# Transposing the feed-forward activations in 32x32 blocks on VectorE with plain DMAs of the blocks, in a fused attention and feed-forward layer

### What does this kernel compute?

```python
def _act_quant(x):
    scale = 127.0 / jnp.clip(jnp.max(jnp.abs(x), axis=-1, keepdims=True), 1e-05)
    return jnp.clip(jnp.round(x * scale), -128.0, 127.0) / scale
...
def _L0_ffn_ref(x, w_gate, w_up, w_down):   # w_gate, w_up: 4096 x 1024; w_down: 1024 x 4096
    gate = jax.nn.silu(_bitlinear(x, w_gate))
    up = _bitlinear(x, w_up)
    return _bitlinear(gate * up, w_down)
...
x = x + _layernorm(_L0_attn_ref(_layernorm(x), L0_attn_wqkv, L0_attn_wo))
x = x + _layernorm(_L0_ffn_ref(_layernorm(x), L0_ffn_w_gate, L0_ffn_w_up, L0_ffn_w_down))
```

### Which lines change?

VectorE turns each 32x32 block of xq and hq in place of the DMA transposes and writes the blocks interleaved (element step 8 for xqs, 32 for hqs). Plain DMAs of 32 partitions then move the blocks: sixteen of 16 KB for a tile's xqT, sixteen of 64 KB for its hqT. The stationary operand is read with a step of 8 or 32 bf16 elements, and the host reorders the weight rows to match. The quantised quarter of h goes through xq, which front3 uses too; front3's wait for the last tile's xqT moves to its start.

```diff
@@ buffers
-    zb = sbuf(esC, "zb", [128, 1024], F32)
+    esZ = ExitStack()
+    zb = sbuf(esZ, "zb", [128, 1024], F32)
+    esZ.close()
+    xqs = sbuf(esC, "xqs", [128, 2048], BF16)
...
-    hq = sbuf(esC, "hq", [128, 4096], BF16)
+    hqs = sbuf(esC, "hqs", [128, 4096], BF16)
@@ program_sync
-                e.dma_start_transpose(
-                    bass.AP(xqT, (j % 2) * 1024,
-                            [[2048, 128], [128, 8], [1, 128]]),
-                    xq[:]).then_inc(d_xqT, 16)
+                for a in range(4):
+                    for b in range(4):
+                        o = (j % 2) * 1024 + a * 256
+                        e.dma_start(xqT[b * 32:b * 32 + 32, o:o + 256],
+                                    xqs[a * 32:a * 32 + 32, b * 256:b * 256 + 256]
+                                    ).then_inc(d_xqT, 16)
...
-                    e.dma_start_transpose(
-                        bass.AP(hqT, (i % 2) * 4096 + qh * 1024,
-                                [[8192, 128], [128, 8], [1, 128]]),
-                        hq[:, qh * 1024:(qh + 1) * 1024]).then_inc(d_hqT, 16)
+                    for a in range(4):
+                        o = (i % 2) * 4096 + a * 1024
+                        e.dma_start(hqT[qh * 32:qh * 32 + 32, o:o + 1024],
+                                    hqs[a * 32:a * 32 + 32,
+                                        qh * 1024:(qh + 1) * 1024]
+                                    ).then_inc(d_hqT, 16)
@@ program_vector, front3
             e.wait_ge(g_r2, j + 1)
+            if j > 0:
+                e.wait_ge(d_xqT, 256 * j)
...
-            if j > 0:
-                e.wait_ge(d_xqT, 16 * j)
-            e.drain()
-            e.tensor_scalar(xq[:], zb[:], MAGIC, None,
-                            ALU.subtract).then_inc(v_xq, 1)
+            e.drain()
+            e.tensor_scalar(xq[:], zb[:], MAGIC, None, ALU.subtract)
+            e.drain()
+            for b in range(4):
+                t = e.transpose(
+                    bass.AP(xqs, b * 256, [[2048, 128], [1, 8], [8, 32]]),
+                    xq[:, b * 256:b * 256 + 256])
+            t.then_inc(v_xq, 1)
+            e.drain()
@@ program_vector, h_quant
             for qh in range(4):
                 e.wait_ge(s_qt, 4 * i + qh + 1)
-                e.tensor_scalar(hq[:, qh * 1024:(qh + 1) * 1024],
-                                hbuf[:, qh * 1024:(qh + 1) * 1024],
-                                MAGIC, None, ALU.subtract).then_inc(v_hq, 1)
-            e.drain()
+                e.tensor_scalar(xq[:], hbuf[:, qh * 1024:(qh + 1) * 1024],
+                                MAGIC, None, ALU.subtract)
+                e.drain()
+                e.transpose(
+                    bass.AP(hqs, qh * 1024, [[4096, 128], [1, 32], [32, 32]]),
+                    xq[:]).then_inc(v_hq, 1)
+                e.drain()
@@ program_tensor, gate_up and down
-                        xo = (ti % 2) * 1024 + k * 128
+                        xo = (ti % 2) * 1024 + k
...
-                            xqT[:, xo:xo + 128],
+                            bass.AP(xqT, xo, [[2048, 128], [8, 128]]),
...
-                    ho = (ti % 2) * 4096 + ic * 128
+                    ho = (ti % 2) * 4096 + ic
...
-                        dp[:, ni * 512:(ni + 1) * 512], hqT[:, ho:ho + 128],
+                        dp[:, ni * 512:(ni + 1) * 512],
+                        bass.AP(hqT, ho, [[8192, 128], [32, 128]]),
@@ host
+    def by_blocks(w):
+        n = w.shape[0] // 128
+        return np.ascontiguousarray(
+            w.reshape(4, n, 32, -1).transpose(1, 0, 2, 3).reshape(w.shape))
+    wg, wu, wd = by_blocks(wg), by_blocks(wu), by_blocks(wd)
```

More of the change, by code:

```diff
@@ L1124, in h_quant @@
             if i > 0:
-                e.wait_ge(d_hqT, 64 * i)
+                e.wait_ge(d_hqT, 256 * i)
             for qh in range(4):
                 e.wait_ge(s_qt, 4 * i + qh + 1)
-                e.tensor_scalar(hq[:, qh * 1024:(qh + 1) * 1024],
-                                hbuf[:, qh * 1024:(qh + 1) * 1024],
-                                MAGIC, None, ALU.subtract).then_inc(v_hq, 1)
-            e.drain()
+                e.tensor_scalar(xq[:], hbuf[:, qh * 1024:(qh + 1) * 1024],
[5 more added lines that the diff above has]
+                e.drain()
         front1(0)
@@ L1344, in gate_up @@
         def gate_up(ti):
-            e.wait_ge(d_xqT, 16 * (ti + 1))
+            e.wait_ge(d_xqT, 256 * (ti + 1))
             for c in range(8):
@@ L1360, in down @@
         def down(ti):
-            e.wait_ge(d_hqT, 64 * (ti + 1))
+            e.wait_ge(d_hqT, 256 * (ti + 1))
             if ti > 0:
```

### What did one profiled run look like?

One profiled execution on the slowest core, in us unless ns is written; L12 is line 12 of the kernel. 1 busy time (PEld: TensorE's weight loads), 2 busy tenths in 40 slices (PEclk: granted clock), 3 DMA queues, 4 the chain that ended last, 5 costly groups with the idle time before them and its releaser, 6 DMA issues.

```text
span 2127.9 us, 37321 instructions; the slowest of 8 cores (2107.9 to 2127.9 us)
## 1 busy us (share of the span) xinstructions
PE 1872.2 (88%) x9856; PEld 924.3 (43%) x9856; DVE 1500.3 (71%) x2558; ACT 996.6 (47%) x1847; POOL 670.9 (32%) x1079
## 2 busy tenths in 40 slices
PE   1599999589899889899999996699999999999997
PEld 0255555234454444444454442244444444444443
DVE  4478887699898789889999980465556665555553
ACT  1034432357788778888787776031122212221221
POOL 1200010045575665666666667100000000000000
PEclk9799999799999999999999998799999999999999
DMA  9477872633646444553424224222222222232111
GB/s 220 128 229 239 250 231 100 115 109 115 155 140 148 134 130 139 145 134 118 109 87 124 74 61 100 74 49 65 51 50 63 52 57 58 50 70 50 35 35 50
DMA packets 212361, 230.97 MB, mean 109 GB/s; under 512 B 146922, under 2 KB 167914, under 8 KB 202948
## 3 DMA queue, kind: packets, MB, share of 16 engines
q1 hardware_dynamic: 172500, 106.80, 20.9%
q10 hardware_dynamic: 23424, 63.06, 9.9%
q0 software_dynamic: 16240, 58.72, 9.7%
HBM read 177.81 MB, written 33.95 MB: 100 GB/s over the span
## 4 chain that ended last, share of the span: by engine, by line
PE 65%; DVE 12%; DVEq 9%; DMA 6%; issue 5%; ACT 1%; ACTq 1%; POOL 1%; POOLq 0%; SPq 0%
PE lp L1353 12%; PE dp L1367 10%; PE acc L1306 9%; PE mp L1266 8%; PE sp L1284 8%; PE pj L1176 7%; DVE mc L983 5%; PE pj L1216 5%; PE cp L1338 3%; DMA wb<-wdt 2%; DVEq L1054 2%; DVEq L1025 1%; DVEq L1041 1%; DVE tri L995 1%; PE mp L1270 1%
## 5 line engine op out<-in xcount | busy, mean ns | idle before, releaser
L983 DVE TENSOR_REDUCE mc<-mp 128x1 f32<-128x512 f32 (+1 forms) x1152 | 697.4, 655 | 77.3 <-PE mp L1266 38.4
L812 ACT ACTIVATE pt<-sp 128x512 bf16<-128x512 f32 (+3 forms) x1280 | 639.5, 532 | 176.7 <-PE sp L1284 62.3
L1266 PE MATMUL mp<-kT,qT 128*128 128x512 bf16 (+1 forms) x1152 | 419.2, 375 | 66.1 <-DVE mc L983 48.8
L1306 PE MATMUL acc<-pt,vP 128*128 128x512 bf16 (+3 forms) x1280 | 447.8, 351 | 27.0 <-ACT pt L812 24.9
L1284 PE MATMUL sp<-qT,kT 128*128 128x512 bf16 (+3 forms) x1280 | 445.2, 352 | 4.4 <-DVE qT L976 4.3
L828 ACT ACTIVATE sgb<-lp,sgu 128x512 f32<-128x512 f32 x128 | 87.8, 687 | 480.1 <-PE lp L1353 480.1
L1353 PE MATMUL lp<-wgS,xqT 128*128 128x512 fp8e4 x1024 | 245.7, 383 | 37.3 <-DVE hbuf L1097 30.5
L1097 DVE SCALAR_TENSOR_TENSOR hbuf<-lp,sgu,sgb 128x512 f32<-128x512 f32 x128 | 95.7, 749 | 251.2 <-PE lp L1353 250.7
L1353 PE MATMUL lp<-wuS,xqT 128*128 128x512 fp8e4 x1024 | 244.4, 382 | 0.0
L1367 PE MATMUL dp<-wdS,hqT 128*128 128x512 fp8e4 x1024 | 225.7, 381 | 4.8 <-DVE outb L1086 4.8
L565 POOL TENSOR_SCALAR rs<-mv 128x1 f32<-128x1 f32 x32 | 7.1, 222 | 633.2 <-DVE mv L1026 633.2
(11 more groups left out here) (110 smaller groups left out, 2034.8 us busy)
## 6 DMA issues: line engine op xcount, KB each, us to landing
xin<-xp SPq DMA_DIRECT2D x32, 512.0 KB, 6.2
wt<-wgt ACTq DMA_DIRECT2D x16, 1024.0 KB, 8.0
wt<-wgt POOLq DMA_DIRECT2D x16, 1024.0 KB, 6.1
wb<-wdt ACTq DMA_DIRECT2D x64, 256.0 KB, 3.7
wt<-wut POOLq DMA_DIRECT2D x16, 1024.0 KB, 6.5
wt<-wdt POOLq DMA_DIRECT2D x16, 1024.0 KB, 5.8
v<-vst ACTq DMA_DIRECT2D x32, 260.0 KB, 3.1
vP<-v SPq DMA_DIRECT2D x8, 1040.0 KB, 13.3
```

The lines of the kernel that those rows point to most:

```text
L812: e.activation(pt[:, u % 6 * 512 + o:u % 6 * 512 + 512], sp[:, u % 3 * 512 + o:u % 3 * 512 + 512], AF.Exp, scale=0.125).then_inc(s_exp, 1)
L983: e.reduce_max(mc[:, j * 8 + c:j * 8 + c + 1], mp[n % 3][:, 0:w], axis=AX).then_inc(v_m, 1)
L1266: x = e.matmul(mp[n % 3][:, 0:w], q[:, i * 128:(i + 1) * 128], k[:, c * 512:c * 512 + w], start=True, stop=not last)
L1306: x = e.matmul(acc[:, ao + o:ao + 512], vP[h // 2 % 2][:, vo:vo + 128], pt[:, po + o:po + 512], start=(kb == 0), stop=(kb == 8 * s_ + 7))
```

### How fast was the old version?

| what | value |
|---|---|
| time, median of 3 (lowest to highest) | 2130.61 us (2123.09 to 2132.28) |
| profiled execution, time; its span on the slowest core | 2129.41 us; 2127.9 us |
| TensorE busy in the span (PE) | 1872.2 us, 88% |
| VectorE busy (DVE) | 1500.3 us, 71% |
| ScalarE busy (ACT) | 996.6 us, 47% |
| one tile of the last stage, 1828 to 1875 us | PE 45.07 of 47.00 us, DVE 27.16, granted clock 1.00 |
| the last stage's share of 16 DMA engines, 1300 to 2128 us | 0.24 |

### What was predicted before the run?

TensorE and VectorE were taken to set the pace in turn. The sum was 2130.6 + 22 (short transposes in 15 tiles) + 5 (head) + 2 (end) = 2160; the prediction was 2158 us, range 2142 to 2195.

### What happened to the run time?

Change in run time: +12.2%.

| what | before | after |
|---|---|---|
| median of 4 runs (lowest to highest) | 2126.85 us (2120.45 to 2132.28) | 2505.21 us (2384.07 to 2532.0) |
| ratio after to before, 95% interval | | 1.1221 (1.1174 to 1.1269) |
| profiled execution: span of the slowest core | 2127.9 us | 2382.5 us |
| one tile in steady state | 47.0 us | 61.3 us |
| VectorE busy in one tile's time | 27.2 us of 47.0 | 51.1 us of 61.3 |

The median holds executions in which the cores of one die had a lower granted clock; the ratio leaves them out, and compares executions of 2384.07 to 2388.57 us, of which the profiled one is the fastest.

What follows compares the result with a forecast made beforehand.

Steps and rivals of the forecast that it cites:

- the size put on the transposes: At a tile's end 1024-wide transposes at 1.2 us each; in front3 four 256-wide ones with two drains at about 1.5 us.
- VectorE's 11 us of idle time at a tile's end: At a tile's end four 1024-wide transposes add some 5 us, and the 11 us of idle time takes them.
- the short transposes of xq: In front3, ahead of the fifth hbuf chunk: about 1.5 us on the path in 15 tiles, 22 us.
- VectorE's stretch to that chunk: Within a tile VectorE runs without a break from the first hbuf chunk to the fifth; TensorE stands still for 1.93 us.
- The forecast's own stop: TensorE's wait before its seventh pair of products: 1.93 us, with about 1.5 us of short transposes added on the path.
- Head and end: Head: TensorE's 6.74 us first wait about 5 us longer; end: last1 of tile 14 starts about 2 us later.
- The weight loads: Loads reading columns 16 and 64 bytes apart: 98 ns beside a product every 215 ns, so they may double unseen.
- The loss of some 175 ns at each product: Strided weight loads at four times, near 390 ns, slow 3072 products; time near 2670 us; one chance in six.

### Why was the prediction wrong?

The kernel became 1.1221 times as long (1.1174 to 1.1269), some 260 us more, where 2158 us, 1.3% more, was forecast. The main cause is the time of VectorE's block transposes when their output has a step: 4.74 us for 1024 bf16 elements of a row, at a step of 64 bytes, and 4.70 us for four of 256, at 16 bytes. With the same transposes writing elements side by side, and all else of the changed kernel kept, they took 1.25 and 1.42 us and the ratio was 1.0308: 1.1221 - 1.0308 = 0.0913, or 194 us, is the price of the step, with the longer stops of TensorE and the slower clock behind them.

- **The step that failed** is the size put on the transposes: each 1024-wide one was estimated at 1.2 us "from the reduction of the same width", the four short ones at 1.5 us together. That reduction reads elements side by side and writes one. The estimate was right for a transpose that writes side by side (1.25 and 1.42 us); for the ones in the diff it was too small, about four times for the long ones (4.74 us) and three times for the short (4.70 us together). The step stood in the diff and was weighed only for the weight loads.
- **A consequence fell with it**: that VectorE's 11 us of idle time at a tile's end take the transposes of the hidden activations. Four of 4.7 us with their subtractions make 22 us, so the next tile's first hbuf chunk came late and TensorE stood still for 5.32 us in a place where it had not waited. With xq put back to the DMA transpose and only the hidden activations transposed on VectorE, the ratio was 1.0647.
- **What held**: that the short transposes of xq, ahead of the fifth hbuf chunk, lie on the path one for one. VectorE's stretch to that chunk was said to run without a break from the first chunk; in the trace before it has one of 1.22 us, ahead of the second chunk, and runs on only from there. TensorE's stop there grew from 1.93 to 7.08 us, 5.15 us for 4.70 us of transposes and their drains. With the hidden activations put back to DMA transposes and only xq transposed on VectorE, the ratio was 1.0539.
- **A term was missing: TensorE's clock.** After stops of 5.32 and 7.08 us the granted clock was at or near 0.50 (1.2 GHz) for the next seven and ten products in one tile, and a tile lost 1.5 + 2.2 us more, some 55 us of the whole in 15 tiles. In the kernel whose transposes write side by side one such stop was 4.11 us, and sixteen products behind it took 5.17 us in place of 3.45; with the stops there filled by sixteen products whose result nothing reads they took 3.48, and the ratio fell from 1.0308 to 1.0188. The forecast's own stop, 1.93 + 1.5 = 3.4 us, was close to those: 12 of that kernel's 15 stops of 3.5 to 4.1 us were followed by the loss, so the sum may well have lacked this term even at its own prices (an estimate; no run has a stop of 3.4 us). With the step's price and the clock's both out, the time was 2166.77 us against the 2158 forecast.
- **Head and end were undersized.** The wait for the first transposed tile grew by 12.1 us, not 5. The smaller part is the four short transposes, 4.7 us; the larger is the sixteen plain DMAs, whose issues alone took 9.85 us on SyncE's queue where the one DMA transpose took 1.34. With the transposes writing side by side this wait was still 16.09 us, against 6.74 before. The last wait grew by 14.8 us, not 2, by the long transposes: with all transposes writing side by side it was 5.88 us, against 4.81 before and 19.64 in the changed kernel.
- **The weight loads were judged rightly.** At steps of 16 and 64 bytes a load took 143 to 148 ns, up from 98, inside the 215 ns of a product; at the full clock eight products kept their 1.72 us. The loss of some 175 ns at each product, near 2670 us in all, that had been given one chance in six did not come.

The Trainium skill, page "Vector Engine (DVE) Microarchitecture Reference", section "Measured stream behaviour on trn2", has 2.50 to 2.51 ns for each column when the output alone steps by 24 words, against 1.05 ns side by side. That figure is for 32-bit elements; with the transposes replaced by plain copies of bf16 elements at a step of 64 bytes, the copy took 2529 ns for 1024 columns, or 2.47 ns each, close to it. The same page of the Trainium skill, section "The reshape front-end and per-opcode configuration", lets a transpose sustain one element per cycle and lane. Without a step the 1.25 us, 1.22 ns for each element, are near the 1.05 ns of the side-by-side streams above; with one the 4.74 us, 4.6 ns for each element, are not. The price of the two together comes from these runs.

What stays open is why a transpose suffers more from the step than a copy (4.74 against 2.53 us), what this copy takes without a step, and whether other steps cost the same; only 16 and 64 bytes ran.

### What carries over to other kernels?

Price a VectorE instruction by a row with the same output pattern, and not only the same width: here the step alone made a transpose 3.8 times as long. Before putting work into idle time, compare the slack with the work at a pessimistic price, and look at the first tiles and the last, where the slack is missing. When a stall on TensorE grows by some microseconds, count the products after it at the lower clock as well: here 4.11 us of standing still cost 1.7 us more behind it. Most stops of about 2 us cost nothing, but not all: in the kernel before, two of the 15 stops ahead of the seventh pair, both of 2.28 us, cost 1.7 us each, as these lines of one of them show (5.13 us for sixteen products).

```profile
1467.74 2.54 PE L1353 MATMUL lp<-wgS,xqT 128*128 128x512 fp8e4 x8 [2.28 <-DVE hbuf L1097]
...
1472.87 1.89 PE L1353 MATMUL lp<-wgS,xqT 128*128 128x512 fp8e4 x8
```

### What did the runs show of the hardware?

- A bf16 transpose of 32x32 blocks on VectorE, 128x1024: 1.25 us with the output side by side, 4.62 to 5.01 us with a step of 64 bytes, and at a step of 16 bytes 4.70 us for 4 x 256. That is 4.6 ns for each element of a row at either step.
- A plain bf16 copy of 128x1024 with a step of 64 bytes in the output: 2.53 us.
- A load of 128x128 bf16 weights with a step of 16 or 64 bytes: 143 to 148 ns against 98, hidden behind products of 512 columns, which kept their 0.215 us at the full clock.
- Sixteen plain DMAs of 16 KB, issued one after another on SyncE's queue, take 9.85 us to issue where one DMA transpose of the same data took 1.34 us at the same place.
- TensorE's granted clock behind stops ahead of the seventh pair of products: it fell in 2 of 15 tiles of the kernel before, whose stops there were 1.1 to 2.3 us long (to a mean of 0.67 over 5.2 us after one of 2.28 us), and in 12 of 15 where they were 3.5 to 4.1 us. In the changed kernel it fell behind every stop of the last stage of 5 us or more.
